# Softmax maxima folded into the queries and keys of a cross-attention and MoE kernel

**Profiler page.** How to read it: one execution, slowest core, us unless ns; L and a number is a source line. 1 busy time by engine, 2 the same in 40 slices (tenths; PEclk the granted TensorE clock), 3 DMA queues, 4 the chain that set the end, 5 groups by cost and what they waited for, 6 DMA issues and landing times.

```text
span 442.4 us, 12755 instructions
## 1 busy us (share of the span) xinstructions
PE 390.5 (88%) x4378; PEld 365.4 (83%) x4379; DVE 296.3 (67%) x825; ACT 233.4 (53%) x497; POOL 200.9 (45%) x258
## 2 busy tenths in 40 slices
PE   4898989989999965159899999999999999999990
PEld 3787868878888854149799999999999999999990
DVE  4576546777787776828456866866859586866550
ACT  3466764556666442017344844845757474845440
POOL 4255351111111110076644765775766766566732
PEclk9999997999999995559999999999999999999995
DMA  7961111111111011051833173282171713233221
GB/s 217 394 239 39 37 38 37 39 49 48 49 36 27 26 47 29 2 179 62 243 43 50 31 228 58 36 240 47 38 236 28 245 31 50 31 48 48 44 34 15
DMA packets 32279, 37.81 MB, mean 85 GB/s; under 512 B 7220, under 2 KB 28664, under 8 KB 32120
## 3 DMA queue, kind: packets, MB, share of 16 engines
q1 hardware_dynamic: 22592, 26.94, 18.0%
q0 software_dynamic: 9024, 10.16, 13.4%
q10 hardware_dynamic: 632, 0.31, 0.3%
HBM read 28.93 MB, written 10.55 MB: 89 GB/s over the span
## 4 chain that ended last, share of the span: by engine, by line
PE 68%; DVE 13%; issue 9%; POOL 4%; ACT 3%; DMA 2%; POOLq 1%; ACTq 0%; DVEq 0%
PE ps L598 9%; PE ps L599 9%; PE ps L603 9%; PE ps L615 7%; PE ps L616 7%; PE ps L614 7%; DVE negmax L866 4%; PE ps L583 2%; PE ps L408 2%; PE ps L441 2%; PE ps L432 2%; PE ps L414 2%; PE ps L447 2%; PE ps L423 1%; PE ps L475 1%
## 5 line engine op out<-in xcount | busy, mean ns | idle before, releaser
L778 ACT ACTIVATE h_chunk<-ps,bias_now 128x256 f32<-128x256 f32 x168 | 79.2, 475 | 96.2 <-PE ps L603 81.1
L1340 POOL DMA_INDIRECT out<-yw,put_idx x48 | 84.3, 1757 | 28.7 <-issue 19.4
L598 PE MATMUL ps<-xT_hi,w_hi 128*128 128x256 f32 x336 | 87.7, 283 | 1.3 <-ACT xT_hi L814 0.8
L599 PE MATMUL ps<-xT_hi,w_lo 128*128 128x256 f32 x336 | 87.1, 281 | 0.0
L614 PE MATMUL ps<-w_hi,hT_lo 128*128 128x256 f32 x296 | 84.2, 285 | 0.0
L615 PE MATMUL ps<-w_lo,hT_hi 128*128 128x256 f32 x296 | 82.6, 279 | 0.0
L616 PE MATMUL ps<-w_hi,hT_hi 128*128 128x256 f32 x296 | 82.5, 279 | 0.0
L603 PE MATMUL ps<-xT_lo,w_hi 128*128 128x256 f32 x336 | 67.0, 281 | 0.0
L598 PEld LDWEIGHTS ps<-xT_hi,w_hi 128*128 128x128 f32 x336 | 63.9, 190 | 2.4 <-ACT xT_hi L814 1.2
L599 PEld LDWEIGHTS ps<-xT_hi,w_lo 128*128 128x128 f32 x336 | 63.9, 190 | 0.0
L1223 DVE TENSOR_TENSOR hT_lo<-h_chunk,hT_hi 128x512 fp32r<-128x512 f32 x84 | 58.3, 694 | 2.9
(11 more groups left out here) (178 smaller groups left out, 670.2 us busy)
## 6 DMA issues: line engine op xcount, KB each, us to landing
w_raw<-in_L_ffn_W SPq DMA_DIRECT2D x16, 1024.0 KB, 7.8
ctxT<-in_ctx SPq DMA_DIRECT2D x16, 128.0 KB, 2.2
out<-x SPq DMA_DIRECT2D x16, 128.0 KB, 1.7
token_table<-xn SPq DMA_DIRECT2D x16, 128.0 KB, 1.7
x_all<-in_x SPq DMA_DIRECT2D x1, 1536.0 KB, 9.2
b_bc<-in_L_ffn_b SPq DMA_DIRECT2D x1, 1024.0 KB, 13.6
out<-yw,put_idx POOLq DMA_INDIRECT x48, 4.0
rows<-token_table,get_idx POOLq DMA_INDIRECT x44, 3.0
```

The costliest lines, as they stand in the source:

```text
L598: pe.matmul(hidden, w_hi[:, c, :], xT_hi[:, c, :], start=(c == 0), stop=False)
L599: pe.matmul(hidden, w_lo[:, c, :], xT_hi[:, c, :], start=False, stop=False)
L778: act.activation(h_chunk[:, f % 4, :], ps[:, f % 4, 0:ITEM], ACT.Gelu_apprx_tanh, bias=bias_now[par][:, f:f + 1]).then_inc(h_act, 1)
L1340: pool.indirect_dma_start(out_rows, bass.IndirectOffsetOnAxis(put_idx[:, half:half + 1], 0), yw[half][:], None, bounds_check=N - 1, oob_is ...
```

**Timings so far.**

| what | value |
|---|---|
| time of the profiled execution, its span | 444.12 us, 442.4 us |
| busy over the span: PE, DVE, ACT, POOL | 88%, 67%, 53%, 45% |
| from 62 to 160 us (98 us): PE, DVE, ACT, POOL busy | 90.95, 74.75, 55.40, 12.91 us |
| granted TensorE clock from 62 to 160 us | 0.97 of full speed |
| from 160 to 185 us: PE busy, granted clock | 11.00 us, 0.65 |
| from 205 to 442 us (experts): PE busy | 223.62 us |

**Task.**

```
x = x + xattn(layernorm(x), ctx)     # x, ctx: (16, 128, 256) f32; 16 heads of 16
    # scores = q k^T / 4; probs = softmax(scores); out = probs v
x = x + ffn(layernorm(x))            # 8 experts, top 2, 256 -> 1024 -> 256, gelu
    # gate = softmax(x Wg + bg); top-2 weights normalised; sum of weighted expert outputs
```

**Patch.** The keys' bias gets a one in a row of the masked-out half (spare_row), so that a query value in that row is added to every score of the head. row_max writes its results to columns 0 and 16 of each 32, for each column half; turn_max transposes two tiles, and VectorE builds two query tiles, q_shift, one for each side: the queries plus the transposed maxima times half_mask. scores_turned reads q_shift in place of qT and is one set of 32 products. Queries are copied with their bias by ScalarE (copy_q) at the place of copy_maxT. Slot one-hots of the first three groups are written by GpSimd (slot_rows). The order of heads in pT is swapped within pairs.

```diff
@@ scores_turned, turn_max (TensorE)
+                pe.wait_ge(qs_s, b + 1)
                 for j in range(GH):
                     for i in range(NG):
                         rows32 = slice(i * 32, (i + 1) * 32)
-                        pe.matmul(ps[:, 4 + i, j * P:(j + 1) * P], km[par][rows32, j // 2, j % 2, :],
-                                  qT[par][rows32, j // 2, :], start=(j == 0), stop=False, tile_position=(i * 32, 0))
-                pe.wait_ge(nmT_sb, b + 1)
-                for j in range(GH):
-                    for i in range(NG):
-                        rows32 = slice(i * 32, (i + 1) * 32)
-                        m = pe.matmul(ps[:, 4 + i, j * P:(j + 1) * P], pick_row[rows32, j, :],
-                                      negmaxT[rows32, :], start=False, stop=(j == GH - 1), tile_position=(i * 32, 0))
+                        m = pe.matmul(ps[:, 4 + i, j * P:(j + 1) * P], km[par][rows32, j // 2, j % 2, :],
+                                      q_shift[rows32, j % 2, j // 2, :], start=True, stop=True,
+                                      tile_position=(i * 32, 0))
...
-                pe.transpose(ps[:, B_NM, 0:P], negmax[:].rearrange("p i r -> p (i r)"), ident[:]).then_inc(nmT_ps, 1)
+                for c in range(DC):
+                    m = pe.transpose(ps[:, B_NM, c * P:(c + 1) * P], negmax[:, c].rearrange("p i r -> p (i r)"),
+                                     ident[:])
+                m.then_inc(nmT_ps, 1)
@@ ScalarE
-            def copy_maxT(b):
-                act.wait_ge(nmT_ps, b + 1)
-                act.copy(negmaxT[:], ps[:, B_NM, 0:P]).then_inc(nmT_sb, 1)
+            def copy_q(b, par):
+                act.wait_ge(q_ps, b + 1)
+                for c in range(DC):
+                    m = act.activation(qT[par][:, c, :], ps[:, B_Q, c * P:(c + 1) * P], ACT.Identity,
+                                       bias=bias_cols[:, NE * FC + c:NE * FC + c + 1])
+                m.then_inc(q_sb, 1)
...
-                    if more1:
-                        copy_maxT(b + 1)
+                    if more2:
+                        copy_q(b + 2, u % 2)
@@ VectorE
-            def copy_q(b, par):
-                dve.wait_ge(q_ps, b + 1)
-                dve.tensor_tensor(qT[par][:], ps[:, B_Q, 0:D].rearrange("p (c n) -> p c n", c=DC),
-                                  bias_cols[:, NE * FC:NE * FC + DC].unsqueeze(2).to_broadcast([P, DC, P]),
-                                  ALU.add).then_inc(q_sb, 1)
+            def shift_queries(b, par):
+                dve.wait_ge(nmT_ps, b + 1)
+                dve.wait_ge(q_sb, b + 1)
+                if not (isinstance(b, int) and b == 0):
+                    dve.wait_ge(st_ps, b * NG)
+                for side in range(2):
+                    m = dve.scalar_tensor_tensor(q_shift[:, side], ps[:, B_NM, 0:D].rearrange("p (c n) -> p c n", c=DC),
+                                                 half_mask[:, 1 - side:2 - side], qT[par][:], ALU.mult, ALU.add)
+                m.then_inc(qs_s, 1)
...
                     if more1:
                         row_max(b + 1)
+                        shift_queries(b + 1, (u + 1) % 2)
                     else:
                         route(q - 1, u)
-                    if more2:
-                        copy_q(b + 2, u % 2)
...
-            def one_hots(q, k):
+            def one_hots(q, k, slots=False):
                 for u in range(U):
-                    dve.tensor_scalar(hot_s[:, k * U + u, :], iota_s[:], slot_f[:, k, u:u + 1], None, ALU.is_equal)
+                    if slots:
+                        dve.tensor_scalar(hot_s[:, k * U + u, :], iota_s[:], slot_f[:, k, u:u + 1], None, ALU.is_equal)
                     m = dve.tensor_scalar(hot_c[:, k * U + u, :], ...
@@ GpSimd
+                    if u == 2 and not (isinstance(q, int) and q == 0):
+                        slot_rows(q)
...
+            def slot_rows(q):
+                wait_alone(pool, slots_s, q)
+                wait_alone(pool, ids_ps, q)
+                for k in range(TOPK):
+                    for u in range(U):
+                        m = pool.tensor_scalar(hot_s[:, k * U + u, :], iota_s[:], slot_f[:, k, u:u + 1], None,
+                                               ALU.is_equal)
+                m.then_inc(slots_hot, 1)
```

More of the change, by code:

```diff
@@ L73, in build_xattn_moe @@
         key_bias = sb("key_bias", [P, DC, 2])
-        is_row = sb("is_row", [P, GH])
-        pick_row = sb("pick_row", [P, GH, P])
+        half_mask = sb("half_mask", [P, 2])
+        spare_row = sb("spare_row", [P, 2])
         earlier = sb("earlier", [P, P], BF16)
@@ L109, in build_xattn_moe @@
         v_ext = [sb(f"v_ext{i}", [P, HEADS, VW]) for i in range(2)]
-        negmax = sb("negmax", [P, NG, 32])
-        negmaxT = sb("negmaxT", [P, P])
+        negmax = sb("negmax", [P, DC, NG, 32])
+        q_shift = sb("q_shift", [P, 2, DC, P])
         pT = sb("pT", [P, NG, GH, P])
@@ L219, in build_xattn_moe @@
         keys_ready = sem("key_mask_and_bias_built")
-        rows_ready = sem("row_picks_built")
         v_set = sem("v_ones_written")
@@ L235, in build_xattn_moe @@
         nmT_ps = sem("negmaxT_in_psum")
-        nmT_sb = sem("negmaxT_in_sbuf")
+        qs_s = sem("shifted_queries_done")
         st_ps = sem("shifted_scoresT_in_psum")
@@ L259, in build_xattn_moe @@
         rank_ps = sem("ranks_in_psum")
-        hot_done = sem("onehots_done")
+        hot_done = sem("column_onehots_done")
+        slots_s = sem("slots_done")
+        slots_hot = sem("slot_onehots_done")
         ids_ps = sem("ids_in_psum")
@@ L389, in place_ids @@
                 pe.wait_ge(hot_done, q + 1)
+                if not (isinstance(q, int) and q == NU):
+                    pe.wait_ge(slots_hot, q + 1)
                 for k in range(TOPK * U):
@@ L461, in times_v @@
                         m = pe.matmul(ps[i * VW:(i + 1) * VW, B_PV, g * P:(g + 1) * P],
-                                      v_ext[par][:, g * GH + i, :], pT[:, g, i, :], start=True, stop=True,
+                                      v_ext[par][:, g * GH + i, :], pT[:, g, i ^ 1, :], start=True, stop=True,
                                       tile_position=(0, i * VW))
@@ L556, in _ @@
             turn_max(0)
-            pe.wait_ge(rows_ready, 1)
             groups(pe, body)
@@ L754, in _ @@
             normalise(1, 1)
+            copy_q(0, 0)
             act.wait_ge(v_set, 2)
@@ L761, in _ @@
             normalise(2, 0)
-            copy_maxT(0)
+            copy_q(1, 1)
             groups(act, body)
@@ L823, in _ @@
         def _(dve):
-            ROUTE_STEPS = 31
+            ROUTE_STEPS = 30
             PER_GROUP = 3 * U + ROUTE_STEPS
@@ L865, in row_max @@
                 for i in range(NG):
-                    m = dve.tensor_reduce(negmax[:, i, 0:GH], ps[:, i, :].rearrange("p (j n) -> p j n", j=GH),
+                    m = dve.tensor_reduce(negmax[:, :, i, 0:32:16],
+                                          ps[:, i, :].rearrange("p (c s n) -> p c s n", c=DC, s=2),
                                           AX_X, ALU.max, negate=True)
@@ L1043, in route_columns @@
             def route_columns():
-                did(dve.tensor_copy(slot_f[:], slot_i[:]))
+                dve.tensor_copy(slot_f[:], slot_i[:]).then_inc(slots_s, 1)
                 did(dve.scalar_tensor_tensor(col_f[:], code[:], -float(TPE), tile_i[:], ALU.mult, ALU.add))
@@ L1085, in _ @@
             did(dve.memset(ids[:], 0.0))
-            did(dve.memset(hot_s[:], 0.0))
+            dve.memset(hot_s[:], 0.0).then_inc(slots_hot, 1)
             dve.memset(hot_c[:], 0.0).then_inc(hot_done, 1)
@@ L1098, in _ @@
             dve.wait_ge(consts, 1)
-            did(dve.tensor_reduce(pair_mask[:], head_mask[:].rearrange("p (i r) -> p r i", r=2), AX_X, ALU.max))
-            did(dve.tensor_reduce(is_row[:], ident[:].rearrange("p (i r) -> p r i", i=NG)[:, 0:GH, :], AX_X, ALU.max))
+            halves = head_mask[:].rearrange("p (i r) -> p r i", r=2)
+            for side in range(2):
+                did(dve.tensor_reduce(pair_mask[:, side:side + 1], halves[:, 1 - side:2 - side, :], AX_X, ALU.max))
+            did(dve.tensor_reduce(spare_row[:], ident[:].rearrange("p (i r) -> p r i", i=NG)[:, 0:32:16, :],
+                                  AX_X, ALU.max))
             dve.wait_ge(bias_ps, 1)
@@ L1103, in _ @@
             settle()
[L1104 to L1107, removed]
+            did(dve.tensor_scalar(half_mask[:], pair_mask[:], 1.0 / SCALE, None, ALU.mult))
+            did(dve.tensor_tensor(key_bias[:],
+                                  bias_cols[:, NE * FC + DC:NBR].unsqueeze(2).to_broadcast([P, DC, 2]),
+                                  pair_mask[:].unsqueeze(1).to_broadcast([P, DC, 2]), ALU.mult))
+            settle()
+            dve.tensor_tensor(key_bias[:], key_bias[:], spare_row[:].unsqueeze(1).to_broadcast([P, DC, 2]), ALU.add
+                              ).then_inc(keys_ready, 1)
             dve.wait_ge(x_in[1], 16)
```

(6 more changed lines are left out.)

**Forecast.** The prediction took VectorE to set the attention stage's period, TensorE only in batches with a short routing share. Later residuals, +5.6 us, and moved slot one-hots, about -2.6 us, summed to +3 us: 447.5 us, range 442 to 452.5 us.

**Effect.** Slower: a run takes 1.5% more time than it did.

| | before | changed | ratio, 95% interval |
|---|---|---|---|
| time, us | 444.52 (444.27 to 448.4, 4 runs) | 451.24 (449.87 to 454.63, 4 runs) | 1.0154 [1.0112, 1.0197] |
| profiled execution, us | 444.12, span 442.4 | 451.81, span 450.1 | |
| first to last transpose of the maxima (16 batches), us | 142.5 | 145.7 | |
| from there to the first product of the experts, us | 33.9 | 34.2 | |
| experts to the end, us | 248.1 | 252.0 | |

What follows compares the result with a forecast made beforehand.

Steps and rivals of the forecast that it cites:

- VectorE sets the period, TensorE only in some batches: Attention stage: VectorE's row_max runs straight into the transpose of the maxima; TensorE sets the period only where routing is short.
- The 0.89 us of products saved on TensorE should not reach the end: Attention stage: dropping 32 pick-row products, 0.89 us a batch, leaves TensorE waiting for VectorE's read of the router logits.
- Each batch's residual starts 0.35 us later, +5.6 us: Attention stage: two shifts at 0.42 us each delay VectorE's residual by 0.35 us in 16 batches, +5.6 us.
- Slot one-hots moved to GpSimd give back 2.6 us: Routing: VectorE saves 0.65 us in two batches of four, one then held by TensorE; about -2.6 us in all.
- Sum +3 us, 447.5 us: Whole kernel: +5.6 us for later residuals and about -2.6 us for slot one-hots, giving 447.5 us.
- the band within 1%: Whole kernel: no change beyond 1% in either direction, chance 0.54.
- the slower side: Whole kernel over 1% slower, chance 0.31: shifts cost all 0.95 us every batch, GpSimd stretches VectorE's one-hots; about 457 us.

**Why the time came out above the forecast.**

The main cause, shown by taking it away and by adding to it: the two shifts of the queries on VectorE, 0.88 us a batch, stand between the transposed maxima and all that VectorE does next. Without them, and with all other parts of the change kept, the kernel took 446.2 us beside 446.5 us for the kernel before (ratio 0.9999 [0.9971, 1.0026]); with a third one of 0.48 us added it took 456.4 us (1.0273 [1.0234, 1.0312]), where the change alone has 451.24 us (1.0154 [1.0112, 1.0197]). By an estimate below, about half of their cost is the longer chain and the other half came with a lower clock in three places of the stage.

Point by point:

- *VectorE sets the period, TensorE only in some batches.* It held for about half of the batches: right before the transpose of the maxima TensorE waited for VectorE's maxima in 9 of 16 batches in the kernel before, and in 8 of 16 in the changed one. The two engines are closely balanced. A third shift, of 0.48 us, lengthened five batches at full clock by 0.36 to 0.41 us each; taking both shifts (0.88 us) away shortened the same five by only 0.09 to 0.23 us. Moving a read of VectorE out of its wait for GpSimd and onto its chain made the kernel slower by 2.7% against the one before, though it took away every wait of TensorE for that read; its stage had a lower clock as well (0.93 beside 0.95), so not all of this loss need be the chain.
- *The 0.89 us of products saved on TensorE should not reach the end, as the next scores wait for VectorE's read of the logits.* It held nearly in full. The kernel before without its products took 444.77 us beside 446.5 us, 2 us of a possible 14.2 us, and TensorE's waits of that kind went from 0.5 to 7.6 us from 60 to 165 us. The changed kernel shows the same waits, 7.5 us.
- *Each batch's residual starts 0.35 us later, +5.6 us.* The delay held: the attention output was taken up 1.37 us after the transpose of the maxima began, before 1.02 us. A shift was priced at 0.42 us by the copy of queries and took 0.48 us alone, 0.88 us for the pair. Its worth in the whole came near: taking the shifts away moved the ratio by 0.0155, which is 6.9 us of 444.5 us. But that the size came near is in part luck, as it is no even toll. Of the 6.9 us by which the two profiled stages differ (145.7 and 138.8 us), 1.8 us lie in the twelve of fifteen intervals between transposes that ran at full clock in both, 0.15 us each. The other 5.1 us lie in the three in which the changed kernel was granted 0.82, 0.69 and 0.84 of the clock and the kernel without shifts all of it.
- *Slot one-hots moved to GpSimd give back 2.6 us.* This term was mis-sized. It counts four groups of batches, while only three have their one-hots moved, which would have made 2.0 us; and with them back on VectorE the kernel took 451.39 us (1.0145 [1.011, 1.0181]), the same within the intervals, with a stage that was 0.6 us longer. Eight of them take GpSimd 4.7 us, and in the last group of batches TensorE waited 2.1 us for them; without that wait its wait for VectorE's xn just behind was 1.5 us longer, so this cost little.
- *Sum +3 us, 447.5 us.* The sum fell short by 3.7 us. In the profiled executions the stretch from the first to the last transpose of the maxima did grow by 3.1 us, and up to the experts it makes 3.8 us. That this equals the sum is luck: it is 6.9 us for the shifts less 3.8 us for the rest of the change, and 2.3 us of these 3.8 lie in one batch, in which the kernel before was granted 0.72 of the clock and the one without shifts all of it. The other 3.9 us lie in the experts, whose code the change leaves alone and which the sum took as fixed: 248.1 us before, 252.0 us after, with granted clocks of 0.87 and 1.00 in their first two stretches of 16 us before and of 0.81 and 0.89 after. So the time left the band within 1%, which had been held likeliest, on the slower side, which had been given 0.31; it stayed within the range of 442 to 452.5 us.

How much of the shifts' 6.9 us is the longer chain as such, and how much the clock, can only be estimated, from one execution of each kernel. Filling TensorE's waits with 0.94 us of products a batch that nobody reads brought two of the three slow intervals to full clock with the shifts in place, and they came out 1.9 us shorter than in the changed kernel and 0.6 us longer than without shifts. The third ran at full clock in the kernel with the early read of the logits and took 7.85 us, where the changed kernel had 9.25 us and the one without shifts 6.66 us; there TensorE itself waited 1.1 us for the shifts. By these numbers about 3.3 us would have gone with the clock and 3.6 us with the chain. The clock does not explain the whole loss: over ten executions each on the same chip, the kernel with these filler products had the higher mean clock (0.948 beside 0.943 without shifts) and still took 451.25 us beside 446.21 us (446.5 us for the kernel before). Why the clock fell where it did stays open. So does the experts' share: their clock was not tried by itself, and one profile of each kernel had the experts take 248.1 to 252.6 us, with no order in it that goes by the change.

The Trainium skill ("TensorE: Matmul & The Clock Gate", section "What's actually happening") says that the clock passes between two levels by how busy the array has been. The traces agree that there are two levels, 0.50 and 1.00 within a stretch, and the fuller TensorE of the kernel with filler products went with the higher clock in the stage (0.99 against 0.95); but the kernel without shifts was as empty as the changed one, 86% busy, and was granted 1.00, so busy shares did not foretell the clock here.

**What to carry to other kernels.**

Work taken off an engine that shares its period with another turns into a wait unless the other's chain gets shorter too; look up which wait ends last just behind the work that is to go. Work put between a result and the engine that holds the chain counts in most rounds, and so can what used to lie for free in one of that engine's waits, once it is moved out of it. Where two engines are balanced this closely, take the suspect away alone and add to it alone, compare the rounds at equal clock, and leave room in the forecast for stages whose clock may move.

**What the runs showed of the hardware.**

- A fp32 product of 128x128 by 128 columns shows as two matmul records: six ran as twelve in 1.60 us, three as six in 0.94 us.
- GpSimd took 0.61 us for a 128x128 f16 compare (mean of 24), for which VectorE took 0.25 us (mean of 24 in the kernel before). Beside it VectorE slowed down: four of its own one-hots took 1.13 us while GpSimd wrote its eight (at 133 us), and 0.97 us when it wrote none (at 141 us); their means were 344 ns, and 311 ns in the kernel where GpSimd wrote none. The Trainium skill ("GPSIMD Engine Reference", section "1. Specifications") says that GpSimd shares its SBUF interfaces with VectorE and contends with some of VectorE's instructions, those in a mode of two ports or with two SBUF inputs; the two means agree with a contention, though no run here shows in which mode these one-hots ran.
- A half-clock stretch came with little idleness before it: in the changed kernel TensorE was busy 3.0 of 4.1 us from 87.4 to 91.5 us at full clock, its longest wait 1.0 us, and then the clock was 0.50 from 92 to 94.5 us.
